# Value products of two attention steps issued one after the other, at every second step

### What is the reference?

```python
# x: (16, 1024, 256), 16 heads of 16
x = x + layernorm(attention(layernorm(x)))       # causal softmax, in and out projections
x = x + layernorm(ffn(layernorm(x)))             # ternary weights, relu, d_ff = 1024
# attention: softmax(q k^T / 4 + causal mask) v
```

### What was edited?

The value products of steps p - 2 and p - 1 are both put behind the scores of step p where p is even, and none where p is odd. So those of even steps stay where they were, and those of odd steps come one step earlier. All units have an even number of steps. "q + last_steps" is the end of the sequence before.

```diff
                 items.append(("mask", g, s))
-                if p >= PV_LAG:
-                    items.append(("pv", *sequence[p - PV_LAG]))
-                elif name == "last":
-                    items.append(("pv", -1, p - PV_LAG + last_steps))
+
+                for q in (p - 2, p - 1) if p % 2 == 0 else ():
+                    if q >= 0:
+                        items.append(("pv", *sequence[q]))
+                    elif name == "last":
+                        items.append(("pv", -1, q + last_steps))
         elif m < PV_LAG:
             items.append(("pv", -1, m - PV_LAG + last_steps))
```

### What does the profiler show before the change?

How to read it: one execution, slowest core, us unless ns; L and a number is a source line. 1 busy time by engine, 2 the same in 40 slices (tenths; PEclk the granted TensorE clock), 3 DMA queues, 4 the chain that set the end, 5 groups by cost and what they waited for, 6 DMA issues and landing times.

```text
span 438.2 us, 10876 instructions; the slowest of 8 cores (430.8 to 438.2 us)
## 1 busy us (share of the span) xinstructions
PE 393.0 (90%) x2947; PEld 235.7 (54%) x2947; DVE 328.6 (75%) x705; ACT 270.0 (62%) x586; POOL 170.8 (39%) x260
## 2 busy tenths in 40 slices
PE   5757889998799999999999989999999999887991
PEld 5745535443245555553465436657666663276991
DVE  2556786889599776888879998878787765657663
ACT  0561026765677677676667776855565767747861
POOL 5543024286665733411214344113444235505242
PEclk9696879999899999999999999999999999999997
DMA  6942310017121102202700021014201000100011
GB/s 179 237 79 74 104 43 2 1 53 165 28 68 46 39 1 64 69 18 62 171 15 3 15 84 51 3 44 127 74 4 50 1 1 2 50 1 1 3 49 48
DMA packets 27112, 23.32 MB, mean 53 GB/s; under 512 B 5760, under 2 KB 26688, under 8 KB 27056
## 3 DMA queue, kind: packets, MB, share of 16 engines
q1 hardware_dynamic: 26704, 22.17, 18.5%
q0 software_dynamic: 352, 0.46, 0.4%
HBM read 7.74 MB, written 2.10 MB: 22 GB/s over the span
## 4 chain that ended last, share of the span: by engine, by line
PE 69%; DVE 8%; issue 6%; DMA 5%; POOL 4%; SPq 3%; ACT 3%; ACTq 0%; DVEq 0%; POOLq 0%
PE acc L1337 13%; PE ring_a L1321 13%; PE ring_d L1355 12%; PE ring_a L1451 5%; PE facc L1466 5%; PE ring_d L1281 5%; PE ring_d L1413 3%; SPq L791 3%; PE ring_d L1358 3%; PE ring_d L1397 2%; DVE pm L1129 2%; PE facc L1355 2%; DVE stats L1251 2%; DMA kst<-kc 2%; POOL rstd L985 1%
## 5 line engine op out<-in xcount | busy, mean ns | idle before, releaser
L1044 ACT ACTIVATE probs<-ring_a 128x512 f32<-128x512 f32 (+3 forms) x384 | 171.3, 494 | 96.9 <-PE ring_a L1321 94.8
L1129 DVE TENSOR_REDUCE pm<-ring_d 128x1 f32<-128x512 f32 (+3 forms) x257 | 159.0, 655 | 24.1 <-PE ring_d L1358 13.3
L1321 PE MATMUL ring_a<-qst,kst 99*128 99x512 bf16 (+3 forms) x384 | 120.8, 335 | 5.5 <-ACT probs L1044 2.5
L1355 PE MATMUL ring_d<-kst,qst 96*128 96x512 bf16 (+3 forms) x331 | 100.6, 335 | 10.4 <-DMA qst<-qc 4.4
L971 POOL TENSOR_SCALAR_AFFINE_SELECT probs<-probs 128x512 f32<-128x512 f32 x64 | 42.2, 661 | 102.5 <-ACT probs L1044 102.3
L1337 PE MATMUL acc<-probs,v 128*17 128x512 f32 (+3 forms) x768 | 80.8, 494 | 0.1
L1321 PEld LDWEIGHTS ring_a<-qst,kst 99*128 99x128 bf16 x384 | 36.2, 99 | 52.0 <-issue 36.2
L1355 PEld LDWEIGHTS ring_d<-kst,qst 96*128 96x128 bf16 x331 | 32.9, 100 | 52.3 <-issue 43.5
L1358 PE MATMUL ring_d<-mask_bf,ident_bf 128*128 128x128 bf16 x226 | 44.8, 225 | 0.0
L1129 DVE TENSOR_REDUCE pm<-facc 128x1 f32<-128x512 f32 (+3 forms) x47 | 30.7, 654 | 5.4 <-PE facc L1358 3.2
L1466 PE MATMUL facc<-w2T,h_hi 128*128 128x256 f32 x128 | 30.5, 319 | 3.5 <-DVE h_lo L685 3.0
(11 more groups left out here) (173 smaller groups left out, 622.4 us busy)
## 6 DMA issues: line engine op xcount, KB each, us to landing
qst<-qc SPq DMA_DIRECT2D x93, 64.0 KB, 2.5
kst<-kc SPq DMA_DIRECT2D x92, 64.0 KB, 2.5
xin<-x SPq DMA_DIRECT2D x4, 512.0 KB, 6.0
xin<-x SPq DMA_DIRECT2D x2, 1024.0 KB, 6.5
out<-y SPq DMA_DIRECT2D x3, 512.0 KB, 2.9
y<-L_ffn_W SPq DMA_DIRECT2D x1, 1024.0 KB, 8.4
vst<-L_attn_W_qkv SPq DMA_DIRECT2D x6, 128.0 KB, 5.5
hat_y<-L_ffn_W SPq DMA_DIRECT2D x1, 512.0 KB, 9.3
```

The lines of the kernel that those rows point to most:

```text
L1044: nc.scalar.activation(probs[seg.step(g, s) % PT][:, j, off:BANK], bank[:, off:BANK], ACT.Exp, scale=SCALE).then_inc(a_taken, 1)
L1129: nc.vector.tensor_reduce(pm[:, k0 // BANK, i, js[0]:js[-1] + 1], bank[:, 0:w * len(js)].rearrange("p (j w) -> p j w", w=w), AX_X, ALU.max ...
L1321: nc.tensor.matmul(bank[:, off:BANK], kst[g % 2][:, j, P * kt:P * (kt + 1)], qst[g % 2][:, c, j, off:BANK], start=True, stop=True).then_in ...
L1355: mm = nc.tensor.matmul(bank[:, n * w:(n + 1) * w], qst[g % 2][0:ROW_MAX, i // CT, j, P * (i % CT):P * (i % CT + 1)], kst[g % 2][0:ROW_MAX ...
```

### What were the times without the change?

| | |
|---|---|
| time, median of 3 | 439.16 us (438.65 to 439.98) |
| profiled execution, span of its slowest core | 438.2 us |
| TensorE matmuls busy | 393.0 us (90%) |
| VectorE busy | 328.6 us (75%) |
| ScalarE busy | 270.0 us (62%), of it exp 171.3 us in 384 instructions |
| GpSimd busy | 170.8 us (39%), of it masks 42.2 us, idle before the masks 102.5 us for ScalarE's exp |
| value products | 768 matmul instructions, 8 to a step |
| chain that ended last | TensorE 69%, VectorE 8%, issue 6%, DMA 5% |

### Faster or slower?

Slower: a run takes 2.0% more time than it did.

| | before | with the change |
|---|---|---|
| median | 439.57 us (438.65 to 440.04, 4 runs) | 448.38 us (447.1 to 449.45, 4 runs) |
| ratio | | 1.020, 95% interval 1.0167 to 1.0234 |
| spans of the cores in the profiled run | 430.8 to 438.2 us | 442.2 to 447.9 us |

The change makes the kernel about 8.8 us slower.

The account below looks back on a forecast made before the run. TensorE, busy 90% of the span, was taken to set the pace: 10 us saved there, some 80% on the path, gives 8 us, less 3 us of costs, net 5 us: 434 us, range 429.5 to 440.5 us.

Parts of the forecast that it names:

- what a pair saves: On TensorE, a second step of value products right behind the first saves 0.22 us per pair, about 47 pairs, 10 us.
- some 80%: Share of the 10 us of saved TensorE time taken to lie on the path, so 8 us shorter.
- the price of the burst: TensorE gives ScalarE and VectorE nothing for 2 us, not 1 us, and more often meets full banks without products.
- I take 3 us for both: Cost set for full banks in steps without products and for odd steps' products needing probabilities, half masked, a step earlier.
- three banks hold 1.65 us of exps against 2 us of products: During double products, ScalarE has 1.65 us of exps in three banks while TensorE supplies nothing for 2 us.
- TensorE hardly waits: Between first scores and last value products, TensorE waits only 3.5 us for row maxima and 2.5 us for exps.
- The 90% of busy time: TensorE's busy share between the first scores and the last value products, read as TensorE setting the pace.
- The other side: VectorE falls behind per burst; TensorE waits 0.3 us in 48 double steps, 14 us against 10: 443 us; slower: chance 0.23.
- Products that wait for masks: Products of odd steps need their probabilities, half of them masked by GpSimd, a step earlier; counted within the 3 us.

### Why was the prediction wrong?

It forecast 434 us, 5 us faster; the kernel became 8.8 us slower, 448.38 us.

**Right: what a pair saves.** The step was that value products lose 0.22 us on each change of shape, 0.09 us going in and 0.13 us coming out, and that a second step of products behind the first pays neither, 10 us in all. One pair took 1.84 us where two single steps and a way in took 2.07 us, and over the whole attention the products fell from 84.4 to 74.1 us, 10.3 us. What share of it shortened the path, put at some 80%, no run tells. The Trainium skill says in "TensorEngine Tiling (Array Packing)", section Key Properties, that a change of tiling mode drains TensorE; the trace agrees as far as the loss goes, 0.22 us for one way in and one way out.

**Wrong: the price of the burst.** The step that failed is "I take 3 us for both", for banks running full and for products wanted earlier. The mechanism was named, but its term was mis-sized: all that grew beside the products measures 20.2 us, 13.4 us of it before the tiles of the two rings. This is the main cause of the outcome: without products to separate them, eight score tiles follow each other, three banks hold three of them, and from there TensorE goes at the pace of its consumers (in one such stretch tiles 0.49 us apart, the pace of the exps, instead of 0.44 us); then, while two steps of products run, no new tile reaches ScalarE and VectorE, which stand idle for tiles 8.6 us and some 4 us longer in all. Before, a product after every four tiles gave the consumers time to empty the banks. Waits before score tiles rose from 8.4 to 16.8 us and before the maxima's tiles from 7.0 to 12.0 us; some 6 us more came over other work. That the consumers' speed carries a good part was shown by leaving out half of each exp and maximum in both kernels: there the change cost 1.2 us (429.62 against 430.83 us) in place of 8.8 us, and what grew beside the products was 12.0 us in place of 20.2 us. Of these 12.0 us 3.3 us stand before the score tiles after a step of 128 columns, where whole exps had 3.5 us: there the length of the exps counts for little, and in one such place of either kernel 0.33 us passed between a score matmul's start and its exp with either length. That a loss of this size needs no early product was shown by pairs put one step later: 447.66 us against 439.26 us for the same kernel with products evenly spaced. Splitting each pair by two score tiles did not help, 449.88 us: the saving went and nearly half of the waits stayed.

**How the size came to be missed.** The forecast compared averages over a pair of steps: three banks hold 1.65 us of exps against 2 us of products, so little is lost. The 0.55 us an exp in it stands in no row: exps of 512 columns that come at once start 0.48 us apart, 1.43 us for three. And three banks cover only the beginning of eight tiles, however empty they are when the tiles begin. The forecast also read from the waits of TensorE, 3.5 us for the maxima and 2.5 us for the exps, that TensorE hardly waits. Taken start to start, TensorE lost 15.4 us before these two kinds of tile even then (8.4 and 7.0 us), 10.6 us of it up to a release by ScalarE or VectorE, so the rings ran full in places before the change. The 90% of busy time hid it too. The Trainium skill warns in "Perfetto Trace Analysis", section Identifying the Most-Contended Engine, that the busy share of matmuls is no good measure of how near TensorE is to its limit; the trace agrees, with 90% before and 89% in a kernel that loses 20 us more beside its products.

**The rivals.** The other side was seen as VectorE falling behind in each burst, 443 us. The sign was right. Of the 14 us that it put at VectorE 5.0 us came, before the maxima's tiles, and the larger part of what can be named was before the score tiles that ScalarE empties, 8.4 us. Products that wait for masks (four of six odd steps have one, not half) were no part of it: 0.1 us of idle time in the change. With every product put one step early and none doubled, the wait for masks is real, 5.7 us, and the kernel took 453.95 us; in the change the first product of each pair covers it. The clock was a small part: between the first scores and the last product it stood at half for 9.8 us of a core's time instead of 6.8 us, worth 1.5 us at most; and with each pair split, where it stood at half for 5.5 us, the kernel was as slow. Transfers of qst made 1.0 us of the 8.4 us.

**Open.** Exps and maxima were halved together, so no run tells their shares apart; the 8.4 and 5.0 us are read from the trace. The 6 us over other work were not taken apart, nor was all of the 12.0 us that stay with halved exps and maxima. Deeper rings weren't tried: the kernel's 3 banks for scores, 3 for maxima, acc and facc are all that it allocates.

### What carries over to other kernels?

In this kernel the work that needs no bank of a ring was what gave the ring's consumers time. Put such work evenly between the work that fills the ring, and count a saved change of shape only after asking what stands in the place that the moved work leaves. Compare the longest stretch without such work with the depth of the ring, tile by tile, not the averages of a period. And read TensorE's waits from start to start of its matmuls, since a record that runs on past its successor's start hides short waits: here the record of a score tile is 0.38 us where the next can start after 0.22 us.

### What did the runs show of the hardware?

TensorE's clock fell around a stall for a transfer of the row maxima. The granted clock by stretches of 2 us (TensorE, weight load, VectorE, ScalarE, GpSimd busy, then clock, DMA share and GB/s), with the change:

```profile
110.00:112.00 2.00, 0.92 (x3) 0.54 (x4) 1.98 (x5) 0.24 (x1) 1.84 (x2) 0.66 0.39 90
112.00:114.00 2.00, 2.00 (x11) 0.98 (x13) 1.14 (x7) 1.38 (x4) 1.21 (x3) 0.50 0.23 66
114.00:116.00 2.00, 2.00 (x19) 0.62 (x11) 1.06 (x5) 0.71 (x3) 1.70 (x4) 0.50 0.00 0
116.00:118.00 2.00, 1.85 (x5) 0.31 (x3) 0.05 (x1) 2.00 (x5) 2.00 (x2) 0.64 0.00 0
```

TensorE stood idle for 2.23 us, until 111.08 us, waiting for qst. The clock's mean of 0.66 from 110 to 112 us puts its fall inside that wait, and it stood at 0.50, 1.2 GHz, until past 116 us. The kernel before has such a fall at the same place on the core of its page, after 2.39 us of idle time until 110.88 us, and a shorter one:

```profile
110.00:112.00 2.00, 1.12 (x5) 0.98 (x6) 1.25 (x7) 0.65 (x2) 1.21 (x3) 0.80 0.40 104
112.00:114.00 2.00, 2.00 (x13) 0.48 (x11) 1.24 (x6) 1.47 (x3) 1.86 (x4) 0.50 0.11 33
114.00:116.00 2.00, 1.59 (x12) 0.40 (x12) 0.73 (x3) 1.17 (x4) 1.84 (x3) 0.84 0.00 0
```

It falls on some cores and not on others, and the spans of the cores, 7.4 us apart before and 5.7 us with the change, go with the clock: with the change, the core with the lowest mean clock (0.951) has the longest span, 447.9 us; before, the core with the highest (0.980) has the shortest, 430.8 us.
